# A graph network kernel: the message stages end on their last group, and another engine clears the sums

## The chip, the core and the metric

The kernel runs on one core of a Trainium2 chip. The core has four compute engines that run their own instruction streams side by side: TensorE (PE; its weight loads are listed as PEld), VectorE (DVE), ScalarE (ACT) and GpSimd (POOL). SyncE (SP) issues transfers. They wait for each other through semaphores. The metric is the device time of one execution in microseconds, as a median over runs.

## The reference

Four graph layers stand one behind the other on 3125 nodes and 50000 edges of width 128. The change touches the second one, a message network of three layers. Each of the three layers computes, cut to what matters:

```
x = concatenate([n[senders], n[receivers], e], axis=-1)
m = relu(x @ msg_w1[l] + msg_b1[l])
m = relu(m @ msg_w2[l] + msg_b2[l])
agg = segment_sum(m, receivers, num_segments=N)
upd = layer_norm(concatenate([n, agg], axis=-1) @ upd_w[l] + upd_b[l], ln_scale[l], ln_offset[l])
n = n + upd
```

## The kernel before

The edges are sorted by receiver at the start of the program (`sort_edges`). The nodes are cut into W = 25 windows of R = 125 nodes, and each window's edges into groups of G = 256. How many groups there are depends on the data: `K.bases[0, W]` holds their total. Here it needs 208 groups, which is 52 turns of four.

A layer is a message stage (`messages`, called three times, named `l1_msg0` to `l1_msg2`; the profile leaves the numbers out and writes `l_msg_`), followed by an update stage (`turn_nodes`, `l_upd_`). A stage is a block: each engine has its own program in it, and at its end every engine drains and meets the others at a barrier before the next block starts (the profile puts these at L125, a line of a helper).

In a message stage every engine runs a loop over turns of four groups (`groups`, `step`), software-pipelined over groups. For a group g:

- SP loads the receivers' places (`rel_b`, L1645) and the encoded edges (`edge`, 256 KB, L1650), four groups ahead, in four buffers.
- GpSimd gathers the senders' rows from DRAM by index (`got`, L1669), two instructions of 128 rows for a group, four groups ahead. It needs the indices that ScalarE copies (`indices`, L1804).
- VectorE makes the one-hots of the receivers (`columns`, L1687, transposed, two groups ahead; `rows`, L1691), adds the second bias (`bias`, L1697), takes the low part of the message (`low_part`, L1702) and adds the group's sum to `M.agg` (`bank`, L1710), one group late.
- ScalarE copies the receiver window's rows (`near`, L1801, two groups ahead), applies the first ReLU (`relu_hidden`, L1810) and the second (`high_part`, L1816).
- TensorE computes the hidden layer of group g + 1 (`products`, L1748 to L1760: gathered rows, edges, receivers), the message of group g (L1769) and the sum of group g - 1 (L1778).

Each of them fetches or makes things ahead by a fixed number of groups, also at the end: the last turn loads and gathers four groups past the last one, and computes the products of one. What ends a stage is VectorE's order:

```
groups(dve, step)
dve.wait_ge(shifted, 1)
total, _ = steps(dve)
w = window(dve, Index(total, offset=-1))
bank(Index(total, offset=-1), 1, w)
```

and on GpSimd, behind its loop, a wait for every gather before it goes to the barrier. At the head of the stage VectorE clears `M.agg` (L1721) and two more tiles, makes the one-hots of groups 0 and 1, waits for `offset_sb` and adds the offset to the nodes (L1733), all ahead of its loop. SP issues the load of `offset_sb` (L1654) behind the four groups' loads.

## Time and profile before

| what | value |
|---|---|
| runs | 3748.01 us median of 3 (3745.7 to 3754.14) |
| the profiled execution | 3748.45 us, span 3746.7 us |
| granted TensorE clock, mean | 0.913 |
| busy: PE, DVE, ACT, POOL | 3193.1, 2374.5, 1813.1, 1413.8 us |
| first message stage, loop | 1197 to 1776 us |
| second and third message stage, loop | from 1857 and from 2519 us |
| clearing of `M.agg` on VectorE (L1721) | 5392 ns, three times |

Busy is the time in which an engine works on an instruction; register, branch, semaphore and transfer-issuing instructions aren't in it. The share over the whole span says little here, since the program is a chain of stages with different limits. A row of the timeline gives start, duration, engine, line, operation, the tile written and the tiles read, and in square brackets how long the engine was idle before and what released it; "issue" means that it waited for nothing that the profile shows. Names with a q (POOLq) are an engine's own sequencer: its drains and semaphore instructions.

### The profile page before, as it was taken

To read this page: it belongs to the slowest core of one execution; us is meant where nothing else is said; L and a number is where in the kernel's file an instruction comes from. 1 tells how busy PE (TensorE), PEld (TensorE's weight loads), DVE (VectorE), ACT (ScalarE), POOL (GpSimd) and SP (SyncE) were. 2 spreads that over 40 slices of the span, in tenths; PEclk is the share of its full clock that TensorE was granted. 3 is DMA by queue.
4 is the path that set the end of the run, shared out by engine and by line. 5 is a ranking of instruction groups with operands and counts; after the bars stand their busy time and mean duration, and the time that the engine had idled before them with its cause. 6 is when DMAs were issued, how large, how long until landed. Compare 5 with 4: busy or idle time off the path is not lost. (4 is left out here: it accounts for less than half of the span.)

```text
span 3746.7 us, 95006 instructions
## 1 busy us (share of the span) xinstructions
PE 3193.1 (85%) x24282; PEld 2884.5 (77%) x24282; DVE 2374.5 (63%) x6785; ACT 1813.1 (48%) x4465; POOL 1413.8 (38%) x1422
## 2 busy tenths in 40 slices
PE   0617999959887999999799999969999993598887
PEld 0315777738674999999599999959999993597766
DVE  4766888852436666666666666656666666896553
ACT  1224555526304666666466666636666662574000
POOL 0001222200003777776277777727777771000000
PEclk9557898869997999999899999989999997798989
DMA  1004666628443777777377777727777771320434
GB/s 28 1 2 138 211 211 209 210 100 292 178 156 106 214 214 213 214 214 206 96 214 214 214 214 214 214 84 213 214 214 214 214 214 29 101 94 27 176 130 152
DMA packets 468805, 615.53 MB, mean 164 GB/s; under 512 B 53572, under 2 KB 408319, under 8 KB 468603
## 3 DMA queue, kind: packets, MB, share of 16 engines
q1 hardware_dynamic: 403704, 426.06, 36.8%
q0 software_dynamic: 61280, 167.27, 16.6%
q10 hardware_dynamic: 3744, 21.28, 1.4%
q8 instruction: 34, 0.56, 0.1%
q14 instruction: 43, 0.35, 0.0%
HBM read 510.26 MB, written 104.16 MB: 164 GB/s over the span
## 5 line engine op out<-in xcount | busy, mean ns | idle before, releaser
L1669 POOL DMA_INDIRECT l_msg_got<-send_rows,l_msg_idx x1272 | 1261.3, 992 | 545.8 <-issue 488.2
L1810 ACT ACTIVATE l_msg_hid_t<-l_msg_ps,l_b 128x256 f32<-128x256 f32 x1254 | 527.1, 471 | 632.1 <-PE l_msg_ps L1760 632.1
L1769 PE MATMUL l_msg_ps<-l_w,l_msg_hid_t 128*128 128x128 f32 x4992 | 657.8, 274 | 0.0
L1769 PEld LDWEIGHTS l_msg_ps<-l_w,l_msg_hid_t 128*128 128x128 f32 x4992 | 610.5, 191 | 0.0
L1754 PE MATMUL l_msg_ps<-l_msg_edge,l_we_h 128*128 128x256 f32 x2508 | 603.7, 303 | 0.0
L1710 DVE TENSOR_TENSOR l_agg<-l_agg,l_msg_ps_a 125x256 f32 x627 | 263.9, 421 | 308.7 <-issue 308.1
L1697 DVE TENSOR_TENSOR l_msg_msg_b<-l_msg_ps,l_b 128x256 f32<-128x256 f32 x624 | 264.9, 425 | 300.6 <-PE l_msg_ps L1769 298.8
L1214 PE MATMUL l_spread_ps<-l_spread_parts,l_spread_at 125*125 125x384 bf16 x2500 | 430.3, 331 | 28.4 <-DMA l_spread_at<-a_cols 23.7
L1754 PEld LDWEIGHTS l_msg_ps<-l_msg_edge,l_we_h 128*128 128x128 f32 x2508 | 433.5, 191 | 0.0
L1214 PEld LDWEIGHTS l_spread_ps<-l_spread_parts,l_spread_at 125*125 125x125 bf16 x2500 | 341.3, 139 | 95.2 <-DMA l_spread_at<-a_cols 24.3
L1748 PE MATMUL l_msg_ps<-ident,l_msg_got 128*128 128x128 f32 x2508 | 379.7, 274 | 36.6 <-DMA l_msg_got<-send_rows,l_msg_idx 36.6
L1760 PE MATMUL l_msg_ps<-l_msg_oh_t,l_msg_near 125*128 125x256 f32 x2508 | 402.5, 283 | 6.2 <-DVE l_msg_oh_t L1687 6.2
L1801 ACT CAST l_msg_near<-l_recv_hl 125x512 fp32r x630 | 390.7, 620 | 2.9 <-issue 1.3
L1754 PE MATMUL l_msg_ps<-l_msg_edge,l_we_l 128*128 128x256 f32 x1254 | 354.5, 283 | 0.0
L1760 PEld LDWEIGHTS l_msg_ps<-l_msg_oh_t,l_msg_near 125*128 125x128 f32 x2508 | 343.5, 190 | 6.9 <-DVE l_msg_oh_t L1687 6.8
L1748 PEld LDWEIGHTS l_msg_ps<-ident,l_msg_got 128*128 128x128 f32 x2508 | 292.1, 142 | 39.2 <-DMA l_msg_got<-send_rows,l_msg_idx 39.1
L1778 PE MATMUL l_msg_ps_a<-l_msg_msg,l_msg_oh 128*128 128x256 f32 x1254 | 304.1, 324 | 3.6 <-DVE l_msg_msg L1702 3.6
L1816 ACT ACTIVATE l_msg_msg<-l_msg_msg_b 128x256 fp32r<-128x256 f32 x624 | 260.3, 417 | 7.1 <-DVE l_msg_msg_b L1697 7.1
L1691 DVE TENSOR_TENSOR l_msg_oh<-iota_f,rel 128x256 fp32r<-128x256 f32 x630 | 263.0, 417 | 0.0
L1702 DVE SCALAR_TENSOR_TENSOR l_msg_msg<-l_msg_msg_b,l_msg_msg 128x256 fp32r<-128x256 f32 x624 | 261.4, 419 | 0.1
L933 POOL TENSOR_TENSOR encode_rstd<-encode_var,encode_power 125x4 f32<-125x4 f32 x100 | 103.5, 1035 | 369.5 <-DVE encode_var L967 369.5
L1754 PEld LDWEIGHTS l_msg_ps<-l_msg_edge,l_we_l 128*128 128x128 f32 x1254 | 241.1, 192 | 0.0
(330 smaller groups left out, 4850.0 us busy)
## 6 DMA issues: line engine op xcount, KB each, us to landing
l_msg_edge<-edges SPq DMA_DIRECT2D x636, 256.0 KB
l_spread_at<-a_cols SPq DMA_DIRECT2D x75, 800.0 KB, 4.3
edges<-encode_both SPq DMA_DIRECT2D x100, 500.0 KB, 6.4
l_msg_rel_b<-rel_rows SPq DMA_DIRECT2D x636, 64.0 KB
encode_raw<-in_edge_attr SPq DMA_DIRECT2D x100, 250.0 KB
l_msg_got<-send_rows,l_msg_idx POOLq DMA_INDIRECT x1272
a_cols<-l_spread_at ACTq DMA_DIRECT2D x25, 800.0 KB
l_spread_a<-a_rows SPq DMA_DIRECT2D x25, 782.0 KB
```

What stands on the lines that cost most here:

```text
L1214: ins = nc.tensor.matmul(ps[b][0:R, 0:3 * D], at_sb[m][0:R, s, 0:R], parts[:, s, :, :].rearrange("p c d -> p (c d)"), start=(s == 0), stop ...
L1669: pool.indirect_dma_start(got[m][:, h, :], None, p_dram, bass.IndirectOffsetOnAxis(ap=idx[m][:, h:h + 1], axis=0)).then_inc(gathered[m], 16)
L1691: nc.vector.tensor_tensor(oh[m][:, :, :], K.iota_f[:, :].unsqueeze(1).to_broadcast([128, 2, 128]), wide(K.rel[:, bass.ds((g * 2).value, 2) ...
L1697: nc.vector.tensor_tensor(msg_b[q][:, :, :], ps2[q][:, :, 0:D], M.b2[:, :].unsqueeze(1).to_broadcast([128, 2, D]), ALU.add).then_inc(biase ...
L1710: nc.vector.tensor_tensor(total, total, ps_a[q][0:R, 0:2 * D], ALU.add).then_inc(banked, 1)
L1748: ins = nc.tensor.matmul(ps1[q][:, c, h * 128:(h + 1) * 128], got[m][:, h, c * 128:(c + 1) * 128], K.ident[:, :], is_transpose=True, start ...
L1754: nc.tensor.matmul(out, weights[:, cols], edge[m][:, part, :], start=False, stop=False, skip_group_check=True)
L1760: ins = nc.tensor.matmul(out, near[q][:, part, cols], oh_t[q][0:R, :], start=False, stop=(c == 1 and part == 0), skip_group_check=True)
L1769: ins = nc.tensor.matmul(ps2[q][:, h, 0:D], hid_t[q][:, c, h * 128:(h + 1) * 128], M.w2[:, c, :], start=(c == 0), stop=(c == 1))
L1778: ins = nc.tensor.matmul(ps_a[q][:, 0:2 * D], oh[m][:, h, :], msg[q][:, h, :, :].rearrange("p c d -> p (c d)"), start=(h == 0), stop=(h == 1))
L1801: nc.scalar.copy(near[q][:, :, :], M.recv_hl[:, bass.ds(w, 1), :, :].rearrange("p a c h -> p (a c) h")).then_inc(near_ready, 1)
L1810: ins = nc.scalar.activation(hid_t[q][:, c, :], ps1[q][:, c, :], ACT.Relu, bias=M.b1[:, c:c + 1])
```

## The change

The loop of every engine runs one turn less. The last round of four groups is written out behind it, and each engine leaves out of it what would belong to a group past the last one; SP and GpSimd have no such round at all. The number of turns but one is worked out once in the sort (`K.turns`). At the head, ScalarE clears `M.agg` from a column of zeros that VectorE makes, and VectorE waits for it ahead of its loop. The offset is loaded second instead of last.

```diff
@@ sort_edges
+            link(nc.vector.tensor_scalar(cnt_i[:, 0:1], end[:, W - 1:W], 3.0, None, ALU.add))
+            link(nc.vector.tensor_scalar(cnt_i[:, 0:1], cnt_i[:, 0:1], 2, None, ALU.logical_shift_right))
+            link(nc.vector.tensor_scalar(K.turns[:, :], cnt_i[:, 0:1], 1.0, None, ALU.subtract))
@@ messages
-        def groups(eng, step):
-
-            total = eng.value_load(K.bases[0:1, W:W + 1], min_val=1, max_val=MAX_GROUPS)
-            with eng.Fori(0, (total + 3) >> 2) as turn:
+        def groups(eng, step, rest=True):
+
+
+            end = eng.value_load(K.turns[0:1, 0:1], min_val=(W + 3) // 4 - 1, max_val=(MAX_GROUPS + 3) // 4 - 1)
+            with eng.Fori(0, end) as turn:
                 for k in four:
-                    step(Index(turn, 4, k), k, turn)
+                    step(Index(turn, 4, k), k, turn, 4)
+            if rest:
+                for k in four:
+                    step(Index(end, 4, k), k, end, 4 - k)
@@ sync
-            for m in four:
+            load(ZERO, 0, False)
+            sp.dma_start(offset_sb[:, :], offset.partition_broadcast(128)).then_inc(offset_in, 16)
+            for m in range(1, 4):
                 load(ZERO + m, m, False)
-            sp.dma_start(offset_sb[:, :], offset.partition_broadcast(128)).then_inc(offset_in, 16)
-            groups(sp, lambda g, k, turn: load(g + 4, k, True))
+            groups(sp, lambda g, k, turn, left: load(g + 4, k, True), rest=False)
@@ gpsimd
-            groups(pool, lambda g, k, turn: gather(g + 4, k))
+            groups(pool, lambda g, k, turn, left: gather(g + 4, k), rest=False)
             _, rounds = steps(pool)
             for m in four:
-                pool.wait_ge(gathered[m], rounds * 32 + 32)
+                pool.wait_ge(gathered[m], rounds * 32)
@@ vector
-            def step(g, k, turn):
+            def step(g, k, turn, left):
                 q = k % 2
                 bias(g, q)
-                columns(g + 2, q, *nth(turn, k, 2), True)
-                rows(g + 2, (k + 2) % 4)
+                if left > 2:
+                    columns(g + 2, q, *nth(turn, k, 2), True)
+                    rows(g + 2, (k + 2) % 4)
...
-            nc.vector.memset(M.agg[:, :, :, :], 0.0).then_inc(cleared, 1)
+            nc.vector.memset(zero[:, :], 0.0).then_inc(zeroed, 1)
...
+            dve.wait_ge(agg_cleared, 1)
             groups(dve, step)
@@ tensor
-                products(g + 1, 1 - q, *nth(turn, k, 1))
+                if left > 1:
+                    products(g + 1, 1 - q, *nth(turn, k, 1))
@@ scalar
-                relu_hidden(g + 1, 1 - q)
-                indices(g + 5, (k + 1) % 4)
-                receiver_rows(g + 2, q, True)
+                if left > 1:
+                    relu_hidden(g + 1, 1 - q)
+                if left > 3:
+                    indices(g + 5, (k + 1) % 4)
+                if left > 2:
+                    receiver_rows(g + 2, q, True)
...
+            act.wait_ge(zeroed, 1)
+            nc.scalar.copy(M.agg[:, :, :, :].rearrange("p w c d -> p (w c d)"), zero[:, :].to_broadcast([R, 2 * D * W])).then_inc(agg_cleared, 1)
```

VectorE, last step of a stage before the change, from the bias of the last group to the block's end. The loop's branch stands between the last two sums (`l_agg`). ISA and REGISTER_ALU are register work, TENSOR_LOAD reads a register.

```order
L1697 TENSOR_TENSOR l_msg_msg_b<-l_msg_ps_1,l_b 128x256
L1687 TENSOR_SCALAR l_msg_oh_t<-l_msg_rel_b,lane_f 128x256
L1691 ISA
L1691 TENSOR_TENSOR l_msg_oh<-iota_f,rel 128x256
L1702 SCALAR_TENSOR_TENSOR l_msg_msg<-l_msg_msg_b,l_msg_msg 128x2x128
L1638 ISA
L1638 TENSOR_LOAD win_of
L1638 ISA x2
L1710 ISA
L1710 TENSOR_TENSOR l_agg<-l_agg,l_msg_ps_a 125x256
L1629 ISA
L1629 COMPARE_AND_BRANCH
```

The same step after the change, in the written-out round, and what follows it.

```order
L1705 TENSOR_TENSOR l_msg_msg_b<-l_msg_ps_1,l_b 128x256
L1710 SCALAR_TENSOR_TENSOR l_msg_msg<-l_msg_msg_b,l_msg_msg 128x2x128
L1645 ISA
L1645 TENSOR_LOAD win_of
L1645 ISA x2
L1718 ISA
L1718 TENSOR_TENSOR l_agg<-l_agg,l_msg_ps_a 125x256
L1626 TENSOR_LOAD bases
L1626 ISA x2
```

Both one-hots are gone from the step, and the branch no longer stands between the last two sums.

GpSimd, a whole message stage after the change: the eight gathers of the first four groups, a loop of eight, and nothing for the last four groups behind it. Before, the same rows stood there, with a loop of one turn more.

```order
L1677 DMA l_msg_got<-send_rows,l_msg_idx 128x256 x8
L1632 TENSOR_LOAD turns
L1632 ISA x2
L1633 UNCONDITIONAL_BRANCH
L1633 ISA
L1677 DMA l_msg_got<-send_rows,l_msg_idx 128x256 x2
```

What moved is the number of turns alone: GpSimd's drain comes behind the gathers of the last group instead of those of four groups past it.

SP, the head of a stage after the change: the offset's load has moved up to stand behind the first group's two loads; it stood behind the fourth group's.

```order
L1652 DMA l_msg_rel_b<-rel_rows 128x256
L1656 TENSOR_LOAD first_of
L1656 ISA x2
L1657 REGISTER_ALU
L1657 DMA l_msg_edge<-edges 128x2x256
L1660 DMA l_msg_offset<-in_L_gnn_ln_offset 128x128
L1652 DMA l_msg_rel_b<-rel_rows 128x256
```

Everything of the groups 1 to 3 is issued behind the offset now.

## Rows read from the trace of the kernel before

**Rows 1.** Stretches: us, then busy (instructions) by engine, clock, DMA share, GB/s

```profile
1208.85:1774.65 565.80, 565.80 (x4924) 565.80 (x4922) 369.20 (x1025) 367.68 (x1026) 404.95 (x411) 1.00 0.76 214
...
1779.20:1790.40 11.20, 0.03 (x1) 0.03 (x1) 0.00 (x0) 0.00 (x0) 0.10 (x1) 0.55 0.17 50
```

**Rows 2.** Timeline of VectorE at the end of the first message stage

```profile
1774.00 0.42 DVE L1710 TENSOR_TENSOR l_agg<-l_agg,l_msg_ps_a 125x256 f32 x1 [0.48 <-issue]
1774.93 0.42 DVE L1697 TENSOR_TENSOR l_msg_msg_b<-l_msg_ps,l_b 128x256 f32<-128x256 f32 x1 [0.50 <-PE l_msg_ps L1769]
...
1776.76 0.42 DVE L1710 TENSOR_TENSOR l_agg<-l_agg,l_msg_ps_a 125x256 f32 x1 [0.47 <-issue]
1778.72 0.42 DVE L1710 TENSOR_TENSOR l_agg<-l_agg,l_msg_ps_a 125x256 f32 x1 [1.55 <-issue]
```

**Rows 3.** Timeline, the start of the update stage behind it

```profile
1785.85 0.34 SPq L1380 DMA_DIRECT2D l_upd_w<-in_L_gnn_upd_w  x1
...
1790.38 2.07 PE L1401 MATMUL l_upd_ps_t<-ident,l_agg 125*128 125x125 f32 x8 [13.54 <-DMA l_upd_w_agg<-in_L_gnn_upd_w]
```

**Rows 4.** The barrier's line, 1774 to 1790: ns min/median/max, first and last start

```profile
L125 POOLq DRAIN  x1: 8230/8230/8230, 1777.4 to 1777.4; - x1
L125 DVEq DRAIN  x1: 434/434/434, 1778.8 to 1778.8; - x1
```

**Rows 5.** The barrier's line over the whole span

```profile
L125 POOLq DRAIN  x30: 34/34/8230, 2.2 to 3729.3; - x30
```

**Rows 6.** The barrier's line at the third message stage, 3096 to 3112

```profile
L125 POOLq DRAIN  x1: 8230/8230/8230, 3098.8 to 3098.8; - x1
L125 DVEq DRAIN  x1: 432/432/432, 3100.2 to 3100.2; - x1
```

**Rows 7.** Timeline of GpSimd's gathers, end of the first message stage

```profile
1763.27 0.95 POOL L1669 DMA_INDIRECT l_msg_got<-send_rows,l_msg_idx  x1 [0.30 <-issue]
...
1774.31 0.95 POOL L1669 DMA_INDIRECT l_msg_got<-send_rows,l_msg_idx  x1 [0.30 <-issue]
```

**Rows 8.** GpSimd's wait for the gathers' landing, the line's last instruction

```profile
L1677 POOLq EVENT_SEMAPHORE  x1: 43/43/43, 1777.2 to 1777.2; - x1
```

**Rows 9.** Timeline of TensorE at the head of the first message stage

```profile
1194.07 1.11 PE L1748 MATMUL l_msg_ps<-ident,l_msg_got 128*128 128x128 f32 x4 [11.90 <-DMA l_msg_got<-send_rows,l_msg_idx]
...
1201.34 0.60 PE L1748 MATMUL l_msg_ps<-ident,l_msg_got 128*128 128x128 f32 x4
...
1204.70 0.74 PE L1760 MATMUL l_msg_ps<-l_msg_oh_t,l_msg_near 125*128 125x256 f32 x4 [2.05 <-DVE l_msg_oh_t L1687]
```

**Rows 10.** Timeline of SP's loads and VectorE's addition at the same head

```profile
1189.79 0.60 SPq L1645 DMA_DIRECT2D l_msg_rel_b<-rel_rows  x1
...
1195.81 0.60 SPq L1654 DMA_DIRECT2D l_msg_offset<-in_L_gnn_ln_offset  x1
...
1200.56 3.49 DVE L1733 TENSOR_TENSOR l_n<-l_n,l_msg_offset 125x3200 f32<-125x3200 f32 x1 [3.46 <-DMA l_msg_offset<-in_L_gnn_ln_offset]
```

**Rows 11.** Timeline of TensorE, the message of the last group

```profile
1773.84 1.05 PE L1769 MATMUL l_msg_ps<-l_w,l_msg_hid_t 128*128 128x128 f32 x8
```

**Rows 12.** Timeline of ScalarE at the head of the first message stage

```profile
1188.45 1.25 ACT L1801 CAST l_msg_near<-l_recv_hl 125x512 fp32r x2 [0.28 <-issue]
1197.48 0.84 ACT L1810 ACTIVATE l_msg_hid_t<-l_msg_ps,l_b 128x256 f32<-128x256 f32 x2 [7.78 <-PE l_msg_ps L1760]
```

**Rows 13.** Groups of ScalarE by shape: busy, mean ns, idle before

```profile
L176 ACT ACTIVATE number<-iota_f 128x4864 bf16<-128x4864 f32 x1 | 4.3, 4256 | 0.9 <-DVE iota_f L168 0.9
```

**Rows 14.** Timeline of GpSimd's gathers at the head

```profile
1190.09 0.96 POOL L1669 DMA_INDIRECT l_msg_got<-send_rows,l_msg_idx  x1 [0.30 <-issue]
...
1195.11 0.95 POOL L1669 DMA_INDIRECT l_msg_got<-send_rows,l_msg_idx  x1 [0.30 <-issue]
...
1202.18 2.69 POOL L1669 DMA_INDIRECT l_msg_got<-send_rows,l_msg_idx  x1 [0.81 <-ACT l_msg_idx L1804]
```

**Rows 15.** Timeline of VectorE in the sort, a neighbour of the added instructions

```profile
54.66 0.18 DVE L287 TENSOR_TENSOR sort_base_f<-sort_end,sort_groups 128x25 f32<-128x25 f32 x1
```

More of the change, by code:

```diff
@@ L194, in __init__ @@
         self.lane_i, self.lane_f = sb("lane_i", [128, 1], I32), sb("lane_f", [128, 1])
-        self.bases = sb("bases", [128, W + 1], I32)
+        self.bases, self.turns = sb("bases", [128, W + 1], I32), sb("turns", [128, 1], I32)
         self.unsorted, self.first_of = sb("unsorted", [128, 1], I32), sb("first_of", [128, GROUPS], I32)
@@ L1606, in messages @@
         msg = [p.sb(f"msg{q}", [128, 2, 2, D], F32R) for q in two]
-        offset_sb = p.sb("offset", [128, D])
+        offset_sb, zero = p.sb("offset", [128, D]), p.sb("zero", [R, 1])
         ps1 = [p.ps(f"ps1_{q}", [128, 2, 256]) for q in two]
@@ L1613, in messages @@
         relu1, biased, high_ready, low_ready, banked = (p.sem(n) for n in ("relu1", "biased", "high_ready", "low_ready", "banked"))
-        offset_in, shifted = p.sem("offset_in"), p.sem("shifted")
+        offset_in, shifted, zeroed, agg_cleared = (p.sem(n) for n in ("offset_in", "shifted", "zeroed", "agg_cleared"))
         idx_ready, begun, ended, asked = p.sem("idx_ready"), p.sem("begun"), p.sem("ended"), p.sem("asked")
@@ L1650, in load @@
                 sp.dma_start(edge[m][:, :, :].bitcast(F32), edges[:, :, bass.ds(begin, G)]).then_inc(e_in[m], 16)
-            for m in four:
+            load(ZERO, 0, False)
+            sp.dma_start(offset_sb[:, :], offset.partition_broadcast(128)).then_inc(offset_in, 16)
+            for m in range(1, 4):
                 load(ZERO + m, m, False)
-            sp.dma_start(offset_sb[:, :], offset.partition_broadcast(128)).then_inc(offset_in, 16)
-            groups(sp, lambda g, k, turn: load(g + 4, k, True))
+            groups(sp, lambda g, k, turn, left: load(g + 4, k, True), rest=False)
             _, rounds = steps(sp)
             for m in four:
-                sp.wait_ge(rel_in[m], rounds * 16 + 16)
-                sp.wait_ge(e_in[m], rounds * 16 + 16)
+                sp.wait_ge(rel_in[m], rounds * 16)
+                sp.wait_ge(e_in[m], rounds * 16)
             sp.sem_inc(ended, 1)
@@ L1719, in step @@
                 bank(g - 1, 1 - q, w)
-            nc.vector.memset(M.agg[:, :, :, :], 0.0).then_inc(cleared, 1)
+            nc.vector.memset(zero[:, :], 0.0).then_inc(zeroed, 1)
             nc.vector.memset(msg[1][:, :, :, :].bitcast(F32), 0.0).then_inc(cleared, 1)
             nc.vector.memset(oh[3][:, :, :].bitcast(F32), 0.0).then_inc(cleared, 1)
-            dve.wait_ge(cleared, 3)
+            dve.wait_ge(cleared, 2)
             dve.sem_inc(oh_ready, 1)
@@ L1780, in sums, with step @@
                 ins.then_inc(summed, 1)
-            def step(g, k, turn):
+            def step(g, k, turn, left):
                 q = k % 2
-                products(g + 1, 1 - q, *nth(turn, k, 1))
+                if left > 1:
+                    products(g + 1, 1 - q, *nth(turn, k, 1))
                 message(g, q)
@@ L1816, in high_part, with step @@
                 nc.scalar.activation(msg[q][:, :, 0, :], msg_b[q][:, :, :], ACT.Relu).then_inc(high_ready, 1)
-            def step(g, k, turn):
+            def step(g, k, turn, left):
                 q = k % 2
-                relu_hidden(g + 1, 1 - q)
-                indices(g + 5, (k + 1) % 4)
-                receiver_rows(g + 2, q, True)
+                if left > 1:
[4 more added lines that the diff above has]
+                    receiver_rows(g + 2, q, True)
                 high_part(g, q)
```

## The prediction

> **What bounds the kernel now.** I read the stretch table first: in the loop of the first message stage, 1208.85 to 1774.65 us, TensorE is busy for 565.80 of 565.80 us at the full granted clock [rows 1]. Nothing that the change does inside the loop can therefore matter: 51 of 52 turns stay as they are. What can matter is the two ends of each of the three stages, where TensorE isn't the bound, so I then read those in order of time.
>
> At the end, the last message sum is added at 1778.72 us for 0.42 us [rows 2], yet the next stage issues its first load only at 1785.85 [rows 3]. That hole belongs to the barrier between the two blocks. The view of the barrier's own line shows who comes last to it: VectorE's drain begins at 1778.8 and takes 0.434 us, GpSimd's begins at 1777.4 and takes 8.230 us, so it ends at 1785.6 [rows 4]. Over the run GpSimd's median drain at a barrier is 34 ns [rows 5]; the long one stands behind a stage in which GpSimd issued gathers, and the third stage has the same 8.230 us, from 3098.8, with VectorE's 0.432 us from 3100.2 [rows 6]. GpSimd comes to its drain late because it waits for the gathers past the last group: the last one is issued at 1774.31 for 0.95 us [rows 7], and the wait for its landing closes at 1777.2 [rows 8].
>
> At the head, TensorE sits idle for 2.05 us before the receivers' products of group 2, at 1204.70, for VectorE's one-hot [rows 9]. VectorE is late because the 3.49 us addition of the offset to the nodes started only at 1200.56, on the offset's landing, and that load was issued at 1195.81, behind four edge loads [rows 10].
>
> **The change part by part.**
>
> *The end: gathers past the last group go.* GpSimd's loop has one turn less, four gathers of two instructions. Its last gather is then that of four steps earlier, issued at 1763.27 instead of 1774.31 (both [rows 7]), 11.04 us. Landing and drain move with it: drain from 1766.3, and with 8.23 us it ends at 1774.6, 4.0 us before VectorE's end below. The barrier's end passes from GpSimd to VectorE.
>
> *The end: VectorE's last steps.* In the last round TensorE leaves out the products of a group that doesn't exist that stand between the sum before, which ends near 1772.2, and the message of the last group at 1773.84 [rows 11], 1.6 us. That message can start right behind the sum instead. Its bias waits no longer for TensorE but for VectorE itself: the sum before it is added at 1774.00 for 0.42 us, so the bias starts at 1774.44 instead of 1774.93 [rows 2], 0.49 us earlier. Everything behind it (ReLU, low part, two sums) is a chain at the same distances. The one-hots that VectorE no longer makes lay in the wait for ScalarE's ReLU and give nothing. The loop's exit, up to now between the last two sums, is passed four steps earlier; of the 1.55 us between them [rows 2] I give it 0.2, since a sum with one register load ahead of it stands 0.47 us after its predecessor and here two loads remain. So the last sum starts at 1778.0, the drain ends at 1778.5, and with 0.2 us for the barrier the next stage starts at 1778.7 instead of 1785.8: **7.1 us** in the first stage. In the third the same working gives 3100.2 - 0.7 + 0.43 + 0.2 = 3100.1 against 8.23 + 3098.8 + 0.2 = 3107.2, also 7.1 [rows 6]. If the 0.7 us of VectorE don't come, it is 6.4. I take 7.0 a stage, **21.0 us**.
>
> *What is late next.* The next stage's TensorE starts on the landing of a weight load, at 1790.38, 4.5 us after the first load [rows 3]; that distance is unchanged, so the gain passes on whole. One thing could change it: the granted clock averages 0.55 from 1779.20 to 1790.40 [rows 1], and TensorE's pause gets 7 us shorter. Whether the low level (1.2 GHz) then covers less or more of the work behind the pause I can't read; up to 3 us at half speed is 1.5 us either way, and I take nothing.
>
> *The head: the clearing moves.* VectorE's clearing of 125x6400 goes; ScalarE gets it after its two copies, which end at 1189.70, and is needed next at 1197.48 [rows 12]. No row shows this copy of one column to 6400; the nearest is 4.256 us for 4864 columns [rows 13], so 5.6 us, ending at 1195.3, and 2.2 us are left. At the rate of the two copies of 512 columns (1.25 us for 1024 [rows 12]) it would take 7.8, which is just the room there is. Either way it costs nothing. TensorE's first products start with the gather's landing at 1194.07 and run on [rows 9], so freeing VectorE alone gives nothing there.
>
> *The head: the offset is loaded second.* It is issued at 1189.79 and the second row of receivers 0.60 us later [rows 10]. At 3.0 us for a landing (a gather's at the head, 1191.05 to 1194.07 [rows 9, 14]) to 4.7 (the offset's own, 1195.81 to 1200.56) and 0.7 for the one-hots of group 1, the addition starts between 1194.1 and 1195.8 and ends between 1197.6 and 1199.3, ahead of the bias of group 0 at 1201.3. The 2.05 us are then gone; with the slower round behind them they are about 2.3.
>
> But the addition then meets GpSimd's first gathers. In the trace a gather that starts while the addition runs takes 2.69 us (from 1202.18, with the addition ending at 1204.05) instead of 0.95 [rows 10, 14]: it is held until 0.82 us after the addition's end. After the change that falls on the second half of group 2's gather, up to now started at 1195.11 [rows 14]. It would end between 1198.4 and 1200.1 and land 1.9 us later (as [rows 7, 8]) to 3.0 us later: 1200.3 to 1203.1. TensorE wants it at 1201.34 [rows 9]. The new wait is 0 to 1.8 us, and I take 0.8. So the head gives 2.3 - 0.8 = 1.5 us a stage, **4.5 us**, bounds 0 and 6.9.
>
> The Trainium skill (SBUF — State Buffer, "Who interferes with whom") says that a VectorE instruction with two SBUF inputs shuts out a GpSimd instruction that reads SBUF, for its whole length, but infers that the writing of descriptors is not held by such an addition. The trace agrees with the first half and not with the second as it stands, since these gathers are held. By the second half no new wait would come and the sum would be 2.4 us lower.
>
> *Added:* three small VectorE instructions in the chain of the sort, once. A neighbour of theirs takes 0.18 us [rows 15], with its wait some 0.2: **0.6 us** more. The written-out round costs no engine an instruction beyond those that its turn had.
>
> **Sum.** The profiled execution took 3748.45 us (span 3746.7), 0.4 above the median shown. 3748.45 - 21.0 - 4.5 + 0.6 = 3723.5 us, 0.65% less.
>
> **The rivals.**
> *GpSimd's drain stretches.* It would now run beside VectorE's two-input instructions and live transfers, which no row shows. It has 4.0 us to spare. At 12 us it costs nothing; at 16 us half of the gain is gone: 3748.45 - 10.5 - 4.5 + 0.6 = 3734 us. For it: gathers are held by such instructions. Against: 8.230 us alike in both stages shown looks like work of its own, not like sharing. Chance 0.08.
> *The drain stays last.* If it lasts until all the other engines' work on the queues is over, or has another cause than the last gathers, only the small terms remain: 3748.45 - 2.1 - 4.5 + 0.6 = 3742.5 us, no change that can be measured. For it: the only cases stand behind the same kind of stage, three in all. Against: in all of them it begins right behind the last landing and outlasts everything. Chance 0.07.
> *Slower: leaving the loop.* Each engine now leaves its loop in mid-work and runs a round of code that it hasn't run before, PE's being some 150 instructions. If the first pass through it stalls, every engine waits in turn. It decides from 8.3 us a stage on, a third of the 24.9 us that I sum; to be slower by what can be told it takes 10.8. Against: the loop's exit today costs VectorE less than 1.1 us of the 1.55 [rows 2], which is the most that I can put on one. Even one such stall on each of three engines, one behind the other, would be 3.3 us a stage: 3733.4. Chance 0.04.
> The Trainium skill (Runtime: NRT & Kernel Launch, "Instruction fetch mechanics") speaks for it in part: a taken branch out of the pages that are held forces a fetch before execution goes on. By it the exit, which falls through, costs nothing; no row here shows a fetch stall in this stage.
> *My case*, 0.81, has its own range of 3717 to 3731: tail 19.2 to 21.3, head 0 to 6.9, clock 1.5 a stage either way, these not all at one end.
>
> **How the numbers follow.** The prediction is my case, 3723.5. The range takes in the stretched drain: 3716 to 3734, which leaves out some 0.14 for the other two and the tails. A measurement tells about 0.2%, 7.5 us, from no change: the bound is 3740.5. Faster: 0.81 + 0.08 = 0.89; the same 0.07; slower 0.04.
>
> **What would show it.** In the profile after: GpSimd's drain behind a message stage begins some 11 us before the stage's last sum and still takes 8.2 us; the last arrival at the barrier is VectorE's; from the last sum to the first weight load there is about 0.7 us instead of 7.1; two sums at the end stand about 1.7 us apart; ScalarE's clearing takes 5.6 us and nobody waits for it; the addition of the offset starts near 1194.9 on the old time scale; TensorE waits some 0.8 us for a gather at group 2 instead of 2.05 us for a one-hot. It would be wrong if the drain's length grows with what runs beside it, or if a new wait shows at the first step after the loop.

## The result and the profile after

The changed kernel takes 3707.1 us in the median of 5 runs (3705.51 to 3714.43), the kernel before 3747.89 in 5 runs beside it. The ratio is 0.9894, with a 95% interval of 0.988 to 0.9908: 40.8 us less. I had forecast 24.5 us less and a range of 3716 to 3734 us, so the direction was right and the gain two thirds larger than forecast. The profiled execution took 3707.1 us, with a span of 3705.4 and a mean granted clock of 0.919 instead of 0.913.

I compare the two traces from barrier to barrier, that is between the times at which ScalarE leaves one barrier and the next. A message stage has a second barrier at its head (L112), 0.6 to 0.7 us behind the first, and is counted from there. In us:

| part | before | after | difference |
|---|---|---|---|
| sort | 47.94 | 48.44 | +0.50 |
| encoding of the edges (`encode_and_count`, untouched by the diff) | 483.82 | 472.10 | -11.72 |
| message stages, three together | 1793.86 | 1762.90 | -30.98 |
| update stages, three together | 182.60 | 179.86 | -2.73 |
| attention and the two `spread` stages | 509.88 | 513.81 | +3.92 |
| all | 3746.66 | 3705.30 | -41.36 |

What is left of the sum (-0.35 us) is spread over the others. The rows of the update stages and of attention show no effect of the change that can be told: in the profiled executions of all 18 kernels of this document the three update stages together take 179.0 to 183.3 us, and attention with the two `spread` stages 509.9 to 514.4. A message stage can be cut further, at VectorE's low parts (one for each of the 208 groups, the `SCALAR_TENSOR_TENSOR` of L1702 before, L1710 after):

| piece of a message stage | before | after | all three |
|---|---|---|---|
| release of the barrier to the low part of group 8 | 39.20, 38.44, 39.25 | 37.99, 36.75, 36.82 | -5.33 |
| to that of group 200 (48 turns) | 529.91, 529.92, 529.92 | 528.63, 528.63, 528.64 | -3.85 |
| to that of group 207, and on to the release | 29.06, 29.02, 29.16 | 21.75, 21.83, 21.84 | -21.82 |

**The end of the stage.** The barrier's line at the end of the first message stage of the changed kernel:

```profile
L125 POOLq DRAIN  x1: 7577/7577/7577, 1752.3 to 1752.3; - x1
...
L125 DVEq DRAIN  x1: 432/432/432, 1764.0 to 1764.0; - x1
```

GpSimd's drain now begins 11.7 us ahead of VectorE's and ends 4.6 us ahead of it; in [rows 4] it ended 6.4 us behind. At the end of the third stage it is the same: GpSimd's drain of 7.577 us begins at 3050.6, VectorE's at 3062.0. VectorE's last steps and the first load of the next stage, of the changed kernel:

```profile
1758.23 0.42 DVE L1705 TENSOR_TENSOR l_msg_msg_b<-l_msg_ps,l_b 128x256 f32<-128x256 f32 x1 [0.51 <-PE l_msg_ps L1779]
...
1760.39 0.42 DVE L1705 TENSOR_TENSOR l_msg_msg_b<-l_msg_ps,l_b 128x256 f32<-128x256 f32 x1
...
1762.20 0.42 DVE L1718 TENSOR_TENSOR l_agg<-l_agg,l_msg_ps_a 125x256 f32 x1 [0.49 <-issue]
1763.94 0.42 DVE L1718 TENSOR_TENSOR l_agg<-l_agg,l_msg_ps_a 125x256 f32 x1 [1.32 <-issue]
```

```profile
1764.65 0.35 SPq L1383 DMA_DIRECT2D l_upd_w<-in_L_gnn_upd_w  x1
```

```profile
1769.15 2.07 PE L1404 MATMUL l_upd_ps_t<-ident,l_agg 125*128 125x125 f32 x8 [6.88 <-DMA l_upd_w_agg<-in_L_gnn_upd_w]
```

The last group's bias (1760.39) follows the sum ahead of it with no wait, where [rows 2] show 0.50 us. The last two sums stand 1.74 us apart instead of 1.96, and from the last sum to the first load it is 0.71 us instead of 7.13. From that load to TensorE's start it is 4.50 us; it was 4.53 [rows 3]. So nothing of the gain is lost behind the barrier.

**The head.** SP, ScalarE, VectorE, GpSimd and TensorE at the head of the first message stage, whose barrier opens at 1176.20, of the changed kernel:

```profile
1178.37 0.61 SPq L1660 DMA_DIRECT2D l_msg_offset<-in_L_gnn_ln_offset  x1
```

```profile
1178.19 5.52 ACT L1844 COPY l_agg<-l_msg_zero 125x6400 f32<-125x6400 f32 x1
```

```profile
1182.91 0.35 DVE L1695 TENSOR_SCALAR l_msg_oh_t<-l_msg_rel_b,lane_f 128x256 fp32r<-128x256 bf16 x1 [2.83 <-DMA l_msg_rel_b<-rel_rows]
...
1183.51 3.48 DVE L1742 TENSOR_TENSOR l_n<-l_n,l_msg_offset 125x3200 f32<-125x3200 f32 x1
```

```profile
1183.70 4.11 POOL L1677 DMA_INDIRECT l_msg_got<-send_rows,l_msg_idx  x1 [0.30 <-issue]
```

```profile
1182.92 1.12 PE L1758 MATMUL l_msg_ps<-ident,l_msg_got 128*128 128x128 f32 x4 [11.67 <-DMA l_msg_got<-send_rows,l_msg_idx]
...
1185.97 0.63 PE L1758 MATMUL l_msg_ps<-ident,l_msg_got 128*128 128x128 f32 x4
...
1190.70 0.66 PE L1758 MATMUL l_msg_ps<-ident,l_msg_got 128*128 128x128 f32 x4 [1.79 <-DMA l_msg_got<-send_rows,l_msg_idx]
```

The clearing takes 5.52 us, ScalarE then still waits 2.49 us for TensorE, and nobody waits for the clearing. The addition starts right behind the one-hots of group 1 and ends at 1186.99, before its next use. A gather that meets it takes 4.11 us instead of 0.95, and TensorE waits 1.79 us for it. In the second and third stage a gather is held too (3.43 and 3.09 us), but TensorE's longest wait for a gather there is 0.2 and 0.45 us. The wait for VectorE's one-hot, 2.05, 1.94 and 2.21 us in the three stages before, is gone in all of them.

**The stage that the diff doesn't touch.** The stretch of the encode stage, before and then after (columns as in [rows 1]):

```profile
293.88:777.70 483.82, 454.73 (x2450) 332.17 (x2450) 381.85 (x1603) 250.53 (x501) 103.64 (x101) 0.87 0.60 201
```

```profile
294.25:766.34 472.09, 444.07 (x2450) 324.43 (x2450) 381.78 (x1603) 249.09 (x501) 103.63 (x101) 0.90 0.60 206
```

The instructions are the same in number, VectorE and GpSimd are busy for the same time, TensorE is busy for 10.7 us less, and the clock is higher. The waits for the rows that are loaded in it, 390 to 750 us, before and then after (us in total, times, longest us):

```profile
PEld encode_ps_in L859 <- DMA encode_raw<-in_edge_attr: 10.3, 17, 0.9
PE encode_ps_in L859 <- DMA encode_raw<-in_edge_attr: 4.6, 13, 0.5
```

```profile
PEld encode_ps_in L862 <- DMA encode_raw<-in_edge_attr: 6.5, 14, 0.8
PE encode_ps_in L862 <- DMA encode_raw<-in_edge_attr: 1.6, 6, 0.4
```

Its weight loads and its products, added up, wait for raw rows for 14.9 us before and for 8.1 us after; a part of the two lies over one another, and TensorE as a whole waits for 12.1 and 7.4. The experiments ask why.

### The profile page after: what moved, and what is told of

It reads as the page before. It is cut to its first block and busy times, and to the rows that moved or that the text cites. A ratio compares the mean times of both kernels' runs of the same rounds, so it can differ in the third digit from the quotient of the medians.

```text
span 3705.4 us, 94613 instructions
## 1 busy us (share of the span) xinstructions
PE 3177.4 (86%) x24240; PEld 2868.2 (77%) x24240; DVE 2359.1 (64%) x6776; ACT 1824.3 (49%) x4447; POOL 1391.6 (38%) x1398
## 5 line engine op out<-in xcount | busy, mean ns | idle before, releaser
L1677 POOL DMA_INDIRECT l_msg_got<-send_rows,l_msg_idx x1248 | 1239.1, 993 | 525.0 <-issue 469.8
L1217 PE MATMUL l_spread_ps<-l_spread_parts,l_spread_at 125*125 125x384 bf16 x2500 | 433.3, 332 | 28.1 <-DMA l_spread_at<-a_cols 22.0
L1710 DVE SCALAR_TENSOR_TENSOR l_msg_msg<-l_msg_msg_b,l_msg_msg 128x256 fp32r<-128x256 f32 x624 | 262.3, 420 | 3.4 <-ACT l_msg_msg L1827 3.3
```

The costliest lines, as they stand in the source:

```text
L1217: ins = nc.tensor.matmul(ps[b][0:R, 0:3 * D], at_sb[m][0:R, s, 0:R], parts[:, s, :, :].rearrange("p c d -> p (c d)"), start=(s == 0), stop ...
L1677: pool.indirect_dma_start(got[m][:, h, :], None, p_dram, bass.IndirectOffsetOnAxis(ap=idx[m][:, h:h + 1], axis=0)).then_inc(gathered[m], 16)
L1710: nc.vector.scalar_tensor_tensor(out=msg[q][:, :, 1, :], in0=msg_b[q][:, :, :], scalar=0.0, in1=msg[q][:, :, 0, :].bitcast(F32), op0=ALU.m ...
```

## Experiments

**One part at a time.** `sort_only` is the kernel before with the sort's part of the change, `head_only` with the head's part; `tail_only` and `gathers_kept` are the changed kernel with one part taken back.

```diff
  sort_only, against before
+        self.bases, self.turns = sb("bases", [128, W + 1], I32), sb("turns", [128, 1], I32)
+            link(nc.vector.tensor_scalar(cnt_i[:, 0:1], end[:, W - 1:W], 3.0, None, ALU.add))
...
```

> The kernel before with only the count of turns added: a tile of 128x1 and three small VectorE instructions in the sort; the message stages are as they were. In the changed kernel the stage that encodes the edges, which the change doesn't touch, took 472.1 us from barrier to barrier instead of 483.8. Theory A: this comes from the shift that the sort's part brings (its tile moves all the tiles that are laid out after it, its instructions the code behind them and the time at which the stage begins, by 0.5 us). Then the stage takes 472 here too, and the kernel 3748 + 0.5 - 11.7 = 3737 us. Theory B: it comes from the program as a whole, from something behind the stage. Then 484 and 3748.5 us. The message stages take 598 us each under both.

Measured: 3737.98 us, ratio 0.997 (0.9958 to 0.9982); encode 470.92 us. Theory A holds to 1 us, B falls. This is the surprise: the part of the change that I had costed at +0.6 us gives 12.

```diff
  tail_only, against after (the head as before)
-            load(ZERO, 0, False)
+            for m in four:
+                load(ZERO + m, m, False)
             sp.dma_start(offset_sb[:, :], offset.partition_broadcast(128)).then_inc(offset_in, 16)
-            for m in range(1, 4):
-                load(ZERO + m, m, False)
...
-            nc.vector.memset(zero[:, :], 0.0).then_inc(zeroed, 1)
+            nc.vector.memset(M.agg[:, :, :, :], 0.0).then_inc(cleared, 1)
...
```

> The changed kernel with the head undone: VectorE clears the aggregates first, the offset is loaded last. Theory A (the encode stage's gain goes with the sort's part): encode 472, a message stage 598.1 - 7.3 = 590.8 us, the kernel 3748 - 11.7 - 22 = 3714. If the clock at the head gives nothing and the tail is all, the stage is 590.8; if the shorter pause ahead of the stage behind gives too, the stages behind (61.0, 63.0 and 58.6 us before) are shorter by up to 2 us each. Rival: with the head undone the gain of a stage is still near 10 us; then my 7.3 for the tail is too small and the head gives nothing.

Measured: 3713.69 us, 0.9904 (0.989 to 0.9918); encode 465.93, message stages 588.82, 590.74 and 590.54. The end, from group 200's low part to the release, takes 21.8 us in all three, as in the changed kernel, so the 7.3 us of the end need nothing of the head's part.

```diff
  head_only, against before
-            for m in four:
+            load(ZERO, 0, False)
+            sp.dma_start(offset_sb[:, :], offset.partition_broadcast(128)).then_inc(offset_in, 16)
+            for m in range(1, 4):
                 load(ZERO + m, m, False)
-            sp.dma_start(offset_sb[:, :], offset.partition_broadcast(128)).then_inc(offset_in, 16)
...
-            nc.vector.memset(M.agg[:, :, :, :], 0.0).then_inc(cleared, 1)
+            nc.vector.memset(zero[:, :], 0.0).then_inc(zeroed, 1)
...
```

> The kernel before with the head's part alone: ScalarE clears, the offset is loaded second; no tile and no instruction in the sort, gathers past the last group stay. If the 2.5 to 3.8 us that a message stage gained beside the tail's 7.3 are the head's: the stage takes 594.5 to 595.6 us instead of 598.1, the barrier's last drain is GpSimd's again at 8.2 us. By my forecast it would be 596.6. Theory A says 483.8 for the encode stage, and 3738 to 3741 us for the kernel by the first, 3744 by the second.

Measured: 3747.31 us, 0.9991 (0.9981 to 1.0); encode 485.76, message stages 596.17, 596.42, 596.58. The head gives 1.0 to 2.0 us a stage against the stages before, near my forecast of 1.5 and less than what I had ascribed to it by then. By time alone this run can't be told from the kernel before. The stretch from the release to group 8 shows it more clearly: the three stages together take 115.3 to 120.2 us in the eleven kernels of this document whose head is as before, and 110.4 to 112.7 in the four with the changed head.

```diff
  gathers_kept, against after
-            groups(pool, lambda g, k, turn, left: gather(g + 4, k), rest=False)
+            groups(pool, lambda g, k, turn, left: gather(g + 4, k))
...
-                if left > 3:
+                if left > 1:
                     indices(g + 5, (k + 1) % 4)
```

> The changed kernel, but GpSimd gathers past the last group again, four gathers of two instructions behind the last turn of its loop, and ScalarE makes their indices; nobody reads them. All the rest is as changed. If the 7.3 us of the tail come from GpSimd's late drain alone (theory): its drain begins some 8 to 11 us later, ends last again, and the release goes back by 6 to 7 us a stage, so the kernel is 3707 + 18 to 21 = 3725 to 3728 us. Rival (the tail's gain is that of the written-out round of the other engines): within 2 us of 3707. GpSimd's drain takes 7.6 us if its length hangs on the code, 8.2 us if it hangs on how late the last gather is.

Measured: 3728.67 us, 0.9946 (0.9933 to 0.996), 21.6 us above the changed kernel. The barrier's line of it:

```profile
L125 DVEq DRAIN  x1: 432/432/432, 1760.3 to 1760.3; - x1
L125 POOLq DRAIN  x1: 8230/8230/8230, 1760.4 to 1760.4; - x1
```

VectorE ends as early as in the changed kernel, and GpSimd's drain holds the barrier alone. It takes 8.224 to 8.230 us again in the three stages, so the rest of the changed kernel isn't what shortens it. It stands behind 424 gathers here and before, behind 416 where it takes 7.571 to 7.577. Whether their number sets its length or how late the last of them is stays open: no run has 424 gathers and an early end, or 416 and a late one.

**Tile or instructions.** Three kernels take the sort's part to pieces; a fourth, `add_late`, belongs to the head.

```diff
  tile_only, against before: the tile without the instructions
+        self.bases, self.turns = sb("bases", [128, W + 1], I32), sb("turns", [128, 1], I32)
  tile_64: the same with sb("turns", [128, 16], I32)
  instr_only, against before: the instructions without the tile
...
+            link(nc.vector.tensor_scalar(cnt_i[:, 0:1], cnt_i[:, 0:1], 1.0, None, ALU.subtract))
```

> The kernel before with only the tile for the count of turns, 128x1, which nothing reads or writes; no instruction is added. It takes 32 bytes of each partition, so all tiles laid out after it lie 32 bytes further. Theory A1 (place of the tiles): the encode stage takes 466 to 472 us as in all three kernels that have the tile and its instructions (470.9, 465.9, 469.2), and its packets of 2000 bytes take 82 ns in the median instead of 84; the kernel 3736. Theory A2 (the instructions: the code's place or the half microsecond by which the stage begins later): 484 to 486 us, 84 ns, 3748.

Measured: 3735.07 us, 0.9964 (0.9953 to 0.9974); encode 475.62. The kernel's time is that of A1; the stage is 3.6 us above the range that I gave for A1.

> The kernel before with only the three VectorE instructions in the sort; they write into a tile that was there. The places of all tiles are those of before. A1: encode 484 us, 84 ns for a packet of 2000 bytes, kernel 3748. A2: 466 to 472, 82 ns, kernel 3736.

Measured: 3751.41 us, 1.0011 (0.9999 to 1.0023); encode 484.61.

> The kernel before with a tile of 128x16 that nothing uses, 64 bytes, in the same place. If A1 holds because the tiles' places change by 32 within 64 bytes (which tiles begin on a multiple of 64 then is as before): encode 484 us, 84 ns, kernel 3748. If any shift does it: 466 to 472, 82 ns, 3736. If A2 holds: 484.

Measured: 3731.9 us, 0.9962 (0.9945 to 0.9979); encode 463.08.

A1 holds in the main and A2 falls: a tile that no instruction names saves 13 us of the kernel, because what is laid out behind it moves by 32 bytes. Moving by 64 saves at least as much (the intervals of the two ratios overlap), so it isn't a matter of multiples of 64. A stage's length is that of one profiled execution and scatters: with the raw rows' tiles in the same place it is 477.8 to 485.8 us in six kernels (mean 482.8) and 465.9 to 475.6 in seven (mean 471.0). The two bands stay apart, but a difference of a few us inside one says nothing. The tile moves the message stages' own tiles too: the 48 turns between group 8 and group 200 take 529.9 us where these lie as before, 528.6 in `tile_only`, 529.3 in `tile_64`. (One of the three stages of `sort_only` takes 532.5; its other two take 528.6.) That is the 1.28 us a stage in the middle row of the second table, with TensorE the bound in all of them; a turn went from 11.040 to 11.013 us.

**Which tiles.** The encode stage loads raw rows in pieces of 512 bytes and stores edges in pieces of 2000.

```diff
  both_even, against before
-        both = [p.sb(f"both{m}", [128, 2, B, TILE], F32R) for m in four]
+        wide_both = [p.sb(f"both{m}", [128, 1088], F32R) for m in four]
+        both = [t[:, 0:1024].rearrange("p (c n) -> p c n", c=2)[:, :, 0:B * TILE].rearrange("p c (k l) -> p c k l", l=TILE) for t in wide_both]
+        pad_b = p.sb("pad_b", [128, 32])
  both_odd: the same tiles
+        both = [t[:, 40:40 + 2 * B * TILE].rearrange("p (c k l) -> p c k l", c=2, l=TILE) for t in wide_both]
  raw_even, against before
+        pad_a = p.sb("pad_a", [128, 48])
         raw = [p.sb(f"raw{m}", [TILE, B, D]) for m in four]
+        pad_b = p.sb("pad_b", [128, 16])
```

> The kernel before (no tile or instruction added in the sort) with only the four tiles changed from which the encode stage stores its edges: each of their two halves of 2000 bytes starts on a multiple of 256 bytes in its partition; all other tiles keep their place within 256 bytes. Reading of the packets so far: a half of 2000 bytes touches 8 or 9 blocks of 256 bytes. The buffers whose halves touch 8 and 9 (starts 0 and 208, 64 and 16, 96 and 48, 32 and 240) have medians of 81 to 82 ns, those with 9 and 9 (160 and 112, 192 and 144, 224 and 176, 128 and 80) 84 to 86, in all kernels. Theory B (blocks): here every packet touches 8, the median is 82 ns or less for all four buffers, and if the stage's length hangs on these packets it is 472 us or less instead of 484; the kernel 3736 or less. Rival (another tile's place does it): packets change, the stage stays at 482 to 486.

Measured: 3750.41 us, 1.0005 (0.9995 to 1.0014); encode 479.27; the 2000-byte packets have a median of 82 ns in all four buffers.

> The same tiles at the same addresses, but the halves start 160 and 112 bytes past a multiple of 256, so every packet touches 9 blocks. Theory B: 85 ns in the median for all four buffers, the stage 484 us or more, 12 us or more above its twin with even starts; the kernel 3748 or more. Rival: both twins have the same length of stage, within 3 us.

Measured: 3748.35 us, 1.0 (0.9988 to 1.0011); encode 477.83; medians of about 85 ns in all four.

Theory B was right on the packets and wrong on the stage. The Trainium skill (DMA: Bandwidth & Descriptors, "How a descriptor splits into AXI transactions") says that a read is cut at multiples of 256 bytes; the packets agree, 82 ns for 8 blocks and 85 for 9. But the twins differ by 1.4 us in the stage, the odd one being the shorter, and by nothing that can be told in the kernel's time: where the stores' tiles lie isn't what the stage's length hangs on. Both twins are a few us below what either theory gave (472 or less, and 482 or more); they lie in the scatter of the kernels whose raw rows' tiles are in the place of before.

> The kernel before with only the four tiles into which the encode stage loads its rows moved by 192 bytes, so that they start on a multiple of 256 (before: 64 past one; in the changed kernel 96 past). A piece of 512 bytes then touches 2 blocks of 256 bytes instead of 3. Theory B read for writes too: the 512-byte packets' mean falls from 29.0 ns by 1 or more, and the stage by some us. Rival: writes don't care, 29.0 and 484 us.

Measured: 3725.01 us, 0.9932 (0.9916 to 0.9949); encode 457.17. The rival falls. Moving four tiles by 192 bytes saves 26.7 us of the stage and 22 of the kernel. The issue of the loads on SP in the stretch from 390 to 740 us (ns min/median/max, first and last start), before, after, and in `raw_even`:

```profile
L829 SPq DMA_DIRECT2D encode_raw<-in_edge_attr x77: 287/600/857, 389.3 to 739.7; - x77
```

```profile
L832 SPq DMA_DIRECT2D encode_raw<-in_edge_attr x78: 287/616/857, 391.3 to 737.3; - x78
```

```profile
L834 SPq DMA_DIRECT2D encode_raw<-in_edge_attr x76: 287/289/367, 393.8 to 719.4; - x76
```

Issuing a load takes 289 ns instead of 600, the stores behind it land 4.7 us after their issue instead of 6.4, and no wait of TensorE for raw rows is left in this stretch. The median issue doesn't tell before from after (600 and 616). The stage's own row in `raw_even`:

```profile
293.59:750.76 457.17, 428.87 (x2450) 315.66 (x2450) 381.81 (x1603) 248.98 (x501) 103.68 (x101) 0.94 0.61 213
```

VectorE's busy time is again the same, and the granted clock is 0.94 where it was 0.87. TensorE is idle for 28.3 us of the stage (the stretch less its busy time), where it was 29.1 before: without the waits for raw rows it waits for VectorE instead. Its busy time, for the same 2450 products, is 25.9 us shorter, and that is nearly all of the 26.7.

**What about the place.** Three more places of the raw rows' tiles, and the changed kernel with these four put back.

```diff
  raw_192, against before (raw_32: 56 and 8; after_raw64, against after: 56 and 8)
+        pad_a = p.sb("pad_a", [128, 32])
         raw = [p.sb(f"raw{m}", [TILE, B, D]) for m in four]
+        pad_b = p.sb("pad_b", [128, 32])
```

> The changed kernel with the four tiles of raw rows alone put back to 64 bytes past a multiple of 256, where the kernel before had them; all other tiles lie as in the changed kernel (within 256 bytes). If the encode stage's 11.7 us are the place of these four: encode 484 us instead of 472, 512-byte packets up to 35 ns again, and the kernel 3707 + 12 = 3719 us, 29 us ahead of before. Rival (other tiles that moved have a part in it): 472 to 478, and 3707 to 3713.

Measured: 3716.8 us, 0.9906 (0.989 to 0.9923); encode 485.56, message stages 587.73, 586.83 and 587.19. The changed kernel's whole gain in the encode stage is gone, and nothing else is.

> The kernel before with the raw rows' tiles moved so that they start 192 bytes past a multiple of 256. So far: start 64, longest common packet 35 ns, encode 484 to 486 us; 96, 31 ns, 466 to 476; 128, 27 ns, 463; 0, 27 ns, 457. Of a write of 512 bytes that starts s past a multiple, the first piece has 256 - s bytes and the last one s. Theory C1 (a short last piece costs): at 192 it has 192 bytes, so 27 ns, 457 to 463 us, kernel 3722 to 3730. Theory C2 (a short first piece costs): 64 bytes as at the start 192: then 484 us, 3748, and the fall from 64 to 128 is of another cause.

Measured: 3748.3 us, 0.9996 (0.9986 to 1.0005); encode 479.38. C1 falls.

> The same with the tiles starting 32 bytes past a multiple of 256. C1: the last piece has 32 bytes, worse than at 64: 484 us or more, perhaps 495, kernel 3748 to 3760. C2: the first piece has 224 bytes, nothing short: 457 to 463, kernel 3722 to 3730.

Measured: 3756.26 us, 1.0016 (1.0006 to 1.0025); encode 490.88. C2 falls too. TensorE's waits for raw rows in it, 390 to 780 us:

```profile
PEld encode_ps_in L861 <- DMA encode_raw<-in_edge_attr: 24.4, 39, 1.0
PE encode_ps_in L861 <- DMA encode_raw<-in_edge_attr: 11.9, 26, 0.6
```

Both theories looked at one end of a write. The shorter of the two end pieces orders the places. I read this afterwards, and no run was forecast by it:

| start past a multiple of 256 | shorter end piece | 512-byte packets: mean, longest duration that over 400 of them have | encode stage |
|---|---|---|---|
| 32 | 32 bytes | 30.0 and 38 ns | 490.9 |
| 64 (before, `after_raw64`, `head_only`, `instr_only`, both twins) | 64 | 28.9 to 29.1 and 35 | 477.8 to 485.8 |
| 192 | 64 | 29.5 and 35 | 479.4 |
| 96 (after, and six others) | 96 | 28.1 to 28.4 and 31 | 465.9 to 475.6 |
| 128 (`tile_64`) | 128 | 27.8 and 27 | 463.1 |
| 0 (`raw_even`, `late_raw_even`) | none | 27.8 and 27 | 457.2, 454.9 |

The median packet is 27 ns in every row. What differs is how many take longer. The two ends aren't quite alike: with 64 bytes the mean is 29.5 ns when the first piece is the short one and 29.1 at most when the last one is.

**The head once more, and a faster kernel.** `add_late` makes the addition of the offset in the first three steps of the written-out round, and loads the offset last again; `late_even` has the stored edges' tiles of `both_even` too, `late_raw_even` the raw rows' tiles on a multiple of 256.

```diff
  add_late, against after
+            def shift(a, b):
+                dve.wait_ge(offset_in, 16)
+                nc.vector.tensor_tensor(nodes[:, a:b, :], nodes[:, a:b, :], offset_sb[0:R, :].unsqueeze(1).to_broadcast([R, b - a, D]),
+                                        ALU.add).then_inc(shifted, 1)
...
+                if last and left > 1:
+                    shift((4 - left) * 9, min((5 - left) * 9, W))
  late_raw_even, against add_late
+        pad_a = p.sb("pad_a", [128, 40])
         raw = [p.sb(f"raw{m}", [TILE, B, D]) for m in four]
+        pad_b = p.sb("pad_b", [128, 24])
```

> The changed kernel, with the addition of the offset taken out of the head: it is made in three parts (9, 9 and 7 of 25 windows) in the first three steps of the written-out round, and the offset is loaded last again. No gather starts beside it then. If the addition cost the head TensorE's 1.79 us wait for group 2's gather: that wait is gone and a message stage takes 585.8 us instead of 587.6, the kernel 3702. If VectorE has no room for 3.5 us in three steps of 2.76 us (it is busy for about 1.9 us of each), the end of the stage comes 1 to 2 us later and the kernel stays at 3707; if each part goes whole onto the chain, 3707 + 3 x (3.7 - 1.8) = 3713.

Measured: 3702.61 us, 0.9891 (0.987 to 0.9911); message stages 586.41, 586.36 and 587.73. No gather is held at its first head (its first eight take 0.94 to 1.04 us) and TensorE has no wait there for one. Up to group 8 a stage gains 1.2 us in the mean, and its end loses 0.34. The intervals of the two ratios overlap, so the kernels' times don't show the gain; the stage's pieces do.

> The kernel whose offset is added in the last round, with the edges' tiles on even starts too. That kernel took 3702.6 us (encode 472.3). By theory B its packets already had one buffer of four at 85 ns and half of the halves on 9 blocks; with all on 8 the stage takes 463 to 470 us and the kernel 3693 to 3700. If only the step from 84 to 82 ns in the median mattered: 3702 as it was.

Measured: 3705.57 us, 0.988 (0.9863 to 0.9896); encode 470.94. As in the twins, the stores' places give nothing: the 463 to 470 us of theory B didn't come.

> The kernel whose offset is added in the last round (3702.6 us, encode 472.3) with the raw rows' tiles on a multiple of 256. If the two gains add up: encode 457, kernel 3702.6 - 15 = 3687 to 3688 us. If the clock takes part of it back in the stages behind: up to 3693.

Measured: 3687.54 us, 0.9831 (0.9814 to 0.9847); encode 454.87. The gains add up. It is faster than both kernels, 19.6 us below the changed one's median.

## Why the forecast missed

**The end** held. I had 7.0 us a stage, 21.0 together; the pieces give 21.8. The drain, VectorE's earlier last steps (0.49 and 0.2 us forecast; from group 200's low part to group 207's it is 18.5 us instead of 19.2, and the last two sums are 0.2 us closer), and the passing of the barrier's end to VectorE came as written. That the drain became 0.65 us shorter cost and gave nothing, since it no longer ends last. The rival by which it stretches and the one by which it stays last both fell.

**The head** held in sum: 4.5 us forecast, 5.3 measured against the one execution before, inside the bounds; that it came so close is partly luck, since this stretch scatters by some 5 us over the kernels with the old head. Its mechanism held as well. The addition began 7.3 us behind the release (1183.51 against 1176.20), as forecast (1194.9 on the old scale). In the first stage the held gather landed when the forecast had it, at 1190.70, which is 1202.1 on the old scale. The wait for it was 1.79 us instead of 0.8 because TensorE came to it 1.0 us sooner, 12.7 us behind the release instead of 13.7: its clock rose to the full level 9.8 us behind the release instead of 12.5, in the middle of its work (0.63 us for four products at 1185.97 that had taken 1.12 at 1182.92). In the other two stages the wait was at most 0.45 us. The earlier rise can't be put down to the change: in the second and third stage it comes 11.4 and 11.2 us behind the release, against 11.3 and 12.2 before, and in `head_only` 12.5, 11.9 and 11.6.

**The sort** held: +0.6 forecast, +0.50 measured. **Leaving the loop** stalled nobody, and that rival fell.

**The step that failed** is the one headed *Added*. I priced three instructions and gave the tile that they fill no price at all. That tile moves 32 bytes of everything laid out behind it, and this is worth 11.7 us in the encode stage (`sort_only`, `tile_only`, `instr_only` and `after_raw64` show it from four sides; the means of the kernels with either place are 11.8 apart) and 3.85 us in the loops. The two together are 15.6 of the 16.3 us by which the gain was larger than forecast. The second part also contradicts the sentence that 51 of 52 turns stay as they are: TensorE was busy for all of the stretch [rows 1], but a turn isn't the same length wherever the tiles lie (11.040 and 11.013 us). A bound engine's busy time is not a fixed price.

**How a load's place reaches the stage's length** is shown in part. With the four tiles moved alone, more or fewer packets of a load take longer, and the issue of loads, the landing of the stores and TensorE's waits for raw rows follow: weight loads and products added, these waits are 36.3 us at a start of 32, 14.9 at 64, 8.1 at 96, none at 0. But the waits aren't where most of the gain lies. TensorE's idle time in the stage is 29.1 us before, 28.0 after and 28.3 in `raw_even`. What shrinks is its busy time for the same instructions, by 10.7 of the 11.7 us after and by 25.9 of the 26.7 in `raw_even`, while the granted clock goes from 0.87 to 0.90 and 0.94. The low level covers 125 us of the stage before, 97 after and 54 in `raw_even`. At the full level the products are no shorter than before: from 390 us on, those of `encode_wt` take 286 ns in the mean before and 285 in `raw_even`, against 431 and 419 at the low level. So the clock carries nearly all of the gain.

Why the clock is granted for longer isn't shown: no run held the waits and changed the clock. The sum of the waits doesn't order it, since at a start of 32, with more than twice the waits of 64, it is 0.88, the low level covering 122 us; there 6.2 of the 7.1 us above the kernel before are idle time (35.2 us). Not tested either: which of the moved tiles sets the turn of the message loop.

## What to carry to other kernels

A new tile costs its place too: before you believe a difference in a stage that a change doesn't touch, run the kernel before with an unused tile of the same size. Start the tiles that short transfers write on a multiple of 256 bytes; here this gave 22 us without touching an instruction, as much as the three ends that the change was about. Where a gain comes out larger than its parts, compare barrier to barrier over the whole program before explaining it at the place of the change. And where a stage got shorter, set its bounding engine's idle time beside its busy time before crediting the waits: here the waits went and the idle time stayed.

## What the runs showed of the hardware

- A write of 512 bytes into a partition takes longer the shorter the smaller of its two end pieces at multiples of 256 bytes is: mean 30.0 ns at 32 bytes, 28.9 to 29.5 at 64, 28.1 to 28.4 at 96, 27.8 at 128 or none. Of a read of 2000 bytes only the number of blocks shows, 82 against 85 ns.
- The same 2450 products of the encode stage keep TensorE busy for 454.7 us at a granted clock of 0.87, 444.1 at 0.90 and 428.9 at 0.94.
- GpSimd's drain behind a message stage takes 8.224 to 8.230 us behind 424 gathers, whether it begins 1.5 us ahead of VectorE's last drain or 0.1 us behind it, and 7.571 to 7.577 behind 416, where it begins 11.5 to 12.0 us ahead.
- A gather that starts while a VectorE addition with two inputs in SBUF runs is held until 0.82 us after its end, in both kernels: 4.11 us long after in the first stage, 2.69 before [rows 14], and 0.95 when none runs.
